# A transformer layer with a mixture of experts on eight cores: 84 copied weight blocks, a split second norm, and a reordered first projection

## The diff under test

There are five parts. (1) Six of an expert's eight pairs of gate and up blocks are copied to `wbf`, 84 blocks in place of 112; the other two pairs are loaded as f32 with a cast in the expert stage. The copies are issued in heads 0 to 11. (2) The second norm's features are moved out of PSUM half by VectorE and half by ScalarE. (3) Chunks of the shared expert alternate between two pairs of PSUM banks. (4) `x` is loaded through five buffers in place of three. (5) The K and Q projections of head 0 are summed in six PSUM banks at once, by groups of four feature chunks, each group after its own modulation vectors; their weights are loaded at the start, and the first V weights before the last two groups.

```diff
-    xl = [at(f"xl{i}", O_Z + i * 8 * KB, 2048, F32) for i in range(3)]
+    xl = [at(f"xl{i}", (O_Z, O_Z + 8 * KB, O_Z + 16 * KB, O_R + 16 * KB, O_R + 24 * KB)[i], 2048, F32) for i in range(5)]
...
+    s_kq0 = [DSem(P, f"s_kq0_{i}") for i in range(2)]
+    kq0_ld = [P.dma(G, pb[2 + i][:, :], (d_wk, d_wq)[i][0, :, :], s_kq0[i]) for i in range(2)]
     for j in order:
         ring.want(mod_srcs(j))
...
-        if i >= 2 and i % 2 == 1 and i // 2 - 1 < 8:
-            run_all(gen_mod(order[i // 2 - 1], ring))
+        if i in (5, 8, 11, 14):
+            run_all(gen_mod(order[(i - 5) // 3], ring))
...
+    kq_ps = [sc[:, q * 512:(q + 1) * 512] for q in range(4)] + [trf[:, :], pz[:, :]]
...
+    def kq_group(g):
+        for u in range(6):
+            w = 0 if u < 4 else 1
+            for dc in range(4 * g, 4 * g + 4):
...
+                kq_tok[u] = P.op(T, lambda t, u=u, w=w, dc=dc, mvg=mvg: t.matmul(
+                    kq_ps[u], pb[2 + w][:, dc * 128:(dc + 1) * 128], mvg, start=(dc == 0), stop=(dc == DC - 1)),
+                    [kq0_ld[w], hT_mod[dc]] + ([sc_free[u]] if g == 0 and u < 4 else []), inc=(dc % 4 == 3))
+
+    for g in range(4):
+        if g == 2:
+            wv_load(0)
+        if g >= 2:
+            run_all(gen_mod(g, ring))
+            run_all(gen_mod(4 + g, ring))
+        modulate(g)
+        kq_group(g)
...
-    run_all(gen_K(0))
-    run_all(gen_Q(0))
     run_all(gen_V(0, range(8)))
...
+                if half == 0:
+                    sc_free[0] = h2_ev[l] = P.op(V, lambda v, dc=dc, dst=dst, src=src: v.tensor_scalar(
+                        dst, src, modc[:, 48 + dc:49 + dc], modc[:, 32 + dc:33 + dc], ALU.mult, ALU.add), w)
+                else:
+                    sc_free[1] = h2_es[l] = P.op(S, lambda s, dc=dc, dst=dst, src=src: s.activation(
+                        dst, src, AF.Identity, scale=modc[:, 48 + dc:49 + dc], bias=modc[:, 32 + dc:33 + dc]), w)
...
-    casts = [(e, hc, w) for e in range(1, NE) for hc in range(HC) for w in range(2)]
+    NCAST = 6
+    casts = [(e, hc, w) for e in range(1, NE) for hc in range(NCAST) for w in range(2)]
...
-            if h < 14 and it[0] == "T" and it[1:] != (0, 0):
+            if h < 12 and it[0] == "T" and it[1:] != (0, 0):
                 cast_some(1 if it[1] < 3 or it[2] % 2 == 0 else 0)
...
-        if h == 13:
+        if h == 11:
             cast_some(len(casts))
...
-                if i == 0:
+                if i == 0 or hc >= NCAST:
                     usrc += [d_wg[i, hc, :, :], d_wu[i, hc, :, :]]
...
+        first = sh_n[0] % 2 == 0
+        sh_n[0] += 1
+        ps = [sc[:, 1024:1536], sc[:, 1536:2048]] if first else dn[0:2]
+        fr = gu_free if first else dn_free
```

More of the change, by code:

```diff
@@ L252, in build_nc @@
     d_y = nc.dram_tensor("yd", [NE * 1024, D], F32)
-    d_wb = nc.dram_tensor("wbf", [NE - 1, 2 * HC, 128, DC * 128], BF16)
+    d_wb = nc.dram_tensor("wbf", [NE - 1, 12, 128, DC * 128], BF16)
     d_out = nc.dram_tensor("out", [LC, 128, D], F32, kind="ExternalOutput")
@@ L477, in ln_b, with wv_load @@
                                               scale=rs[i][:, 0:1]), [b] + list(waits))
-    s_x = [DSem(P, f"s_x{i}") for i in range(3)]
-    x_free = [None] * 3
+    wv_sem = [[DSem(P, f"s_wv{i}_{k}") for k in range(2)] for i in range(2)]
+    wv_ld = {}
+    wv_free = [None, None]
+    def wv_load(g):
+        i = g % 2
+        wv_ld[g] = [P.dma(G, wvb[i][k][:, :], d_wv[g, k, :, :], wv_sem[i][k], [wv_free[i]]) for k in range(2)]
+    s_x = [DSem(P, f"s_x{i}") for i in range(5)]
+    x_free = [None] * 5
     n1_free = [None] * 2
@@ L489, in x_load @@
     def x_load(s):
-        i = s % 3
+        i = s % 5
         loads[s] = P.dma(Y, xl[i][:, :], d_ximg[s, :, :], s_x[i], [x_free[i]])
-    for s in range(3):
+    for s in range(5):
         x_load(s)
@@ L501, in fr_b @@
         nts[s] = t
-        x_free[s % 3] = t
-        if s + 3 < TC:
-            x_load(s + 3)
+        x_free[s % 5] = t
+        if s + 5 < TC:
+            x_load(s + 5)
     hT_evs = []
@@ L527, in build_nc @@
         if i < TC:
-            ctxs[i] = ln_a(xl[i % 3], [loads[i]])
+            ctxs[i] = ln_a(xl[i % 5], [loads[i]])
         if 0 <= i - 1 < TC:
@@ L532, in build_nc @@
             fr_c(i - 2)
-        if i >= 2 and i % 2 == 1 and i // 2 - 1 < 8:
-            run_all(gen_mod(order[i // 2 - 1], ring))
-    assert len([j for j in order if j in mod_done]) == 8
-    mod_last = max((mod_done[j] for j in order), key=lambda t: t[1])
+        if i in (5, 8, 11, 14):
+            run_all(gen_mod(order[(i - 5) // 3], ring))
     hT_v = [t for t in hT_evs if t[0] is P.sem[V]][-1]
@@ L539, in build_nc, with modulate @@
     hT_mod = []
[L540 to L544, removed]
+    kq_ps = [sc[:, q * 512:(q + 1) * 512] for q in range(4)] + [trf[:, :], pz[:, :]]
+    kq_tok = {}
+    def modulate(g):
+        for dc in range(4 * g, 4 * g + 4):
+            hT_mod.append(P.op(V, lambda v, dc=dc: v.tensor_scalar(
+                hT[:, dc * 2048:(dc + 1) * 2048], hT[:, dc * 2048:(dc + 1) * 2048],
+                modc[:, 16 + dc:17 + dc], modc[:, dc:dc + 1], ALU.mult, ALU.add),
+                [mod_done[g], mod_done[4 + g], hT_v, hT_s]))
+    def kq_group(g):
+        for u in range(6):
+            w = 0 if u < 4 else 1
+            for dc in range(4 * g, 4 * g + 4):
+                if w == 0:
+                    mvg = hT[:, dc * 2048 + u * 512:dc * 2048 + (u + 1) * 512]
+                else:
+                    mvg = bass.AP(hT, dc * 2048 + (u - 4) * 1024, [[DC * 2048, 128], [256, 4], [1, 128]])
+                kq_tok[u] = P.op(T, lambda t, u=u, w=w, dc=dc, mvg=mvg: t.matmul(
[9 more added lines that the diff above has]
+        kq_group(g)
     kt, qt, vtk = {}, {}, {}
@@ L550, in build_nc @@
     z_last = {}
[L551 to L557, removed]
     def gen_K(h):
@@ L567, in gen_K @@
                     start=(dc == 0), stop=(dc == DC - 1)),
-                    [ld, pj_free[b], hT_mod[dc]] if dc == 0 or h == 0 else (), inc=(dc == DC - 1))
+                    [ld, pj_free[b]] if dc == 0 else (), inc=(dc == DC - 1))
                 yield 1.0
@@ L611, in gen_V @@
                     wv_load(g + 2)
+    for u in range(6):
+        if u < 4:
+            kt[0] = sc_free[u] = P.op(S, lambda s, u=u: s.activation(
+                kb[0][:, u * 512:(u + 1) * 512], kq_ps[u], AF.Copy), [kq_tok[u]])
+        else:
+            qt[0] = P.op(S, lambda s, u=u: s.activation(
+                qb[0][:, (u - 4) * 512:(u - 3) * 512], kq_ps[u], AF.Copy, scale=SCALE), [kq_tok[u]])
     mods_of = {h: [[8, 9, 10, 11, 12, 13, 14, 15][h]] for h in range(8)}
@@ L627, in slot_units @@
         return u
-    ring.want([d_wk[0, :, :], d_wq[0, :, :]])
     for h in range(NH):
         ring.want(slot_units(h))
-    wv_load(0)
     wv_load(1)
@@ L643, in slot_gens @@
             yield from gen_mod(j, ring, ga_b if j < 12 else gb_b)
-    pb_free = {(i, k): t_tab0 if i == 0 else None for i in range(4) for k in (False, True)}
+    pb_free = {(i, k): t_tab0 if i == 0 else kq_tok[5] for i in range(4) for k in (False, True)}
     pt_free = [None] * 3
     pt_rot = [0]
-    tr_free = [None]
-    pz_free = [None, None]
+    tr_free = [qt[0]]
+    pz_free = [qt[0], qt[0]]
     col_free = [None] * 8
@@ L836, in build_nc @@
     h2_ev = {}
+    h2_es = {}
     trf_tok = [None]
@@ L858, in c_c @@
                 dc = half * 8 + k
[L859 to L863, removed]
+                dst = h2[:, h0 + dc * 128:h0 + (dc + 1) * 128]
+                src = sc_bf[:, half * 1024 + k * 128:half * 1024 + (k + 1) * 128]
+                w = [tp, mod_done[15], mod_done[19], pe_att, act_att] if k == 0 else ()
+                if half == 0:
+                    sc_free[0] = h2_ev[l] = P.op(V, lambda v, dc=dc, dst=dst, src=src: v.tensor_scalar(
+                        dst, src, modc[:, 48 + dc:49 + dc], modc[:, 32 + dc:33 + dc], ALU.mult, ALU.add), w)
+                else:
+                    sc_free[1] = h2_es[l] = P.op(S, lambda s, dc=dc, dst=dst, src=src: s.activation(
+                        dst, src, AF.Identity, scale=modc[:, 48 + dc:49 + dc], bias=modc[:, 32 + dc:33 + dc]), w)
         n2_free[l % 2] = tp
@@ L870, in c_d @@
                 gsew[:, dc * 9:dc * 9 + 9], start=(dc == 0), stop=(dc == DC - 1)),
-                [h2_ev[l], tr_free[0]] if dc == 0 else (), inc=(dc == DC - 1))
-    casts = [(e, hc, w) for e in range(1, NE) for hc in range(HC) for w in range(2)]
+                [h2_ev[l], h2_es[l], tr_free[0]] if dc == 0 else (), inc=(dc == DC - 1))
+    NCAST = 6
+    casts = [(e, hc, w) for e in range(1, NE) for hc in range(NCAST) for w in range(2)]
     s_cast = [DSem(P, f"s_cast{e}") for e in range(1, NE)]
@@ L972, in build_nc @@
     gu_free = [sc_free[2], sc_free[3]]
+    dn = [pj[:, 0:512], pj[:, 512:1024], pz[:, :]]
+    dn_free = []
+    sh_n = [0]
+    sh_act = [None]
     def sh_half(c, half, bufs):
+        first = sh_n[0] % 2 == 0
+        sh_n[0] += 1
```

(16 more changed lines are left out.)

## What the kernel has to compute

```python
mod = (_silu(c) @ wmod).reshape(4, 6, 1, -1)
sa, ca, ga, sb, cb, gb = (mod[:, i] for i in range(6))
...
h = _layernorm(x) * (1 + ca) + sa          # x: 4 x 2048 x 2048, f32
q, k, v = (einsum('bsd,hed->bhse', h, W) for W in (W_Q, W_K, W_V))
scores = where(causal, -1e9, einsum('bhse,bhme->bhsm', q, k) * scale)
z = einsum('bhsm,bhme->bhse', softmax(scores), v)
x = x + ga * einsum('bhse,hde->bsd', z, W_O)
h = _layernorm(x) * (1 + cb) + sb
ew, ei = top_k(h @ gate_w.T, 2)            # 8 experts
routed = sum over the two of softmax(ew) * (silu(h @ w_gate) * (h @ w_up)) @ w_down
shared = silu(h @ sh_gate.T) * (h @ sh_up.T) @ sh_down.T
x = x + gb * (routed + sigmoid(h @ se_gate_w.T) * shared)
```

## Where the time went without the edit

| | |
|---|---|
| median of three runs (lowest, highest) | 2188.47 us (2170.3, 2200.26) |
| the profiled execution: time, span | 2178.58 us, 2177.0 us |
| TensorE matmul (PE) busy | 1904.2 us (87%) |
| VectorE (DVE) busy | 773.2 us (36%) |
| ScalarE (ACT) busy | 454.6 us (21%) |
| GpSimd (POOL) busy | 330.1 us (15%) |
| moved by DMA, mean rate | 374.39 MB, 172 GB/s |
| HBM read, written | 539.61 MB, 101.32 MB |
| chain that ended last | PE 72%, DMA 12%, DVE 8%, issue 3% |

### Its profile

How to read it: one execution, slowest core, us unless ns; L and a number is a source line. 1 busy time by engine, 2 the same in 40 slices (tenths; PEclk the granted TensorE clock), 3 DMA queues, 4 the chain that set the end, 5 groups by cost and what they waited for, 6 DMA issues and landing times.

```text
span 2177.0 us, 30371 instructions; the slowest of 8 cores (2156.4 to 2177.0 us)
## 1 busy us (share of the span) xinstructions
PE 1904.2 (87%) x11971; PEld 1109.3 (51%) x11971; DVE 773.2 (36%) x1445; ACT 454.6 (21%) x692; POOL 330.1 (15%) x577
## 2 busy tenths in 40 slices
PE   2459899999999999993737888999999999999698
PEld 1225556666666666661413444556556556655243
DVE  3532344444444444442514662111111111110077
ACT  2331322222232222220201111010111111111011
POOL 1110110111111111111200013222212211211121
PEclk9678888999999999996859999999999999999899
DMA  9996489999999999999998466889889999989976
GB/s 215 229 207 99 68 108 142 118 135 128 141 130 130 137 132 133 135 131 131 131 156 190 154 162 113 152 196 201 244 205 232 243 228 232 220 246 184 227 262 250
DMA packets 84946, 374.39 MB, mean 172 GB/s; under 512 B 14144, under 2 KB 14784, under 8 KB 74816
## 3 DMA queue, kind: packets, MB, share of 16 engines
q0 software_dynamic: 67520, 296.03, 80.0%
q1 hardware_dynamic: 17280, 76.34, 10.3%
HBM read 539.61 MB, written 101.32 MB: 294 GB/s over the span
## 4 chain that ended last, share of the span: by engine, by line
PE 72%; DMA 12%; DVE 8%; issue 3%; another core or an unknown queue 2%; ACT 2%; POOL 0%; DVEq 0%; SPq 0%; ACTq 0%; POOLq 0%
PE sc L1159 12%; PE sc L978 10%; PE pj L598 10%; PE pj L564 9%; PE pj L580 5%; PE pj L1183 5%; DMA rA<-wmod 4%; PE pj L816 4%; PE pj L419 3%; PE sc L666 3%; PE pz L738 3%; DMA gy<-yd,slots 3%; PE pz L1183 2%; DMA xl<-ximg 2%
## 5 line engine op out<-in xcount | busy, mean ns | idle before, releaser
L1159 PE MATMUL sc<-xgT,rD 128*128 128x320 bf16 x2048 | 281.0, 300 | 1.3 <-DVE xgT L1131 1.3
L564 PE MATMUL pj<-hT,rA 128*128 128x512 bf16 x1024 | 247.7, 394 | 6.4 <-DVE hT L541 2.8
L598 PE MATMUL pj<-wv,hT 128*128 128x256 bf16 x2048 | 251.6, 278 | 0.0
L676 ACT ACTIVATE pb<-sc,negm 128x2048 bf16<-128x2048 f32 (+7 forms) x128 | 155.4, 1218 | 445.5 <-DVE negm L673 210.0
L1159 PEld LDWEIGHTS sc<-xgT,rD 128*128 128x128 bf16 x2048 | 200.9, 98 | 81.2 <-issue 1.4
L673 DVE TENSOR_REDUCE negm<-sc 128x1 f32<-128x2048 f32 (+7 forms) x128 | 169.2, 1353 | 195.2 <-PE sc L669 190.7
L978 PE MATMUL sc<-h,rD 128*128 128x512 bf16 x1024 | 227.1, 384 | 10.9 <-ACT acts L986 7.1
L598 PEld LDWEIGHTS pj<-wv,hT 128*128 128x128 bf16 x2048 | 200.4, 100 | 29.4 <-issue 1.2
L816 PE MATMUL pj<-wo,zp 128*128 128x512 bf16 x512 | 125.6, 402 | 56.2 <-DMA wo<-wo 45.4
L722 DVE COPY pt<-trf 128x1024 bf16<-128x1024 bf16 (+1 forms) x160 | 102.0, 637 | 192.3 <-PE trf L714 192.3
L978 PEld LDWEIGHTS sc<-h,rD 128*128 128x128 bf16 x1024 | 100.1, 99 | 132.5 <-issue 16.8
(11 more groups left out here) (134 smaller groups left out, 2032.8 us busy)
## 6 DMA issues: line engine op xcount, KB each, us to landing
rD<-wbf POOLq DMA_DIRECT2D x112, 512.0 KB, 13.8
rA<-wmod POOLq DMA_DIRECT2D x96, 512.0 KB, 24.8
rD<-wd POOLq DMA_DIRECT2D x64, 512.0 KB, 15.9
wbf<-wg POOLq DMA_DIRECT2D x56, 512.0 KB, 34.5
wbf<-wu POOLq DMA_DIRECT2D x56, 512.0 KB, 34.3
xl<-ximg SPq DMA_DIRECT2D x16, 1024.0 KB, 11.4
yd<-yp SPq DMA_DIRECT2D x32, 512.0 KB, 8.5
rA<-wk POOLq DMA_DIRECT2D x16, 512.0 KB, 19.5
```

What stands on the lines that cost most here:

```text
L564: tm = P.op(T, lambda t, dc=dc, b=b, q=q: t.matmul(pj[:, b * 512:(b + 1) * 512], buf[:, dc * 128:(dc + 1) * 128], hT[:, dc * 2048 + q * 51 ...
L598: tm = P.op(T, lambda t, dc=dc, b=b, k=k, c0=c0: t.matmul(pj[:, b * 512 + k * 256:b * 512 + (k + 1) * 256], hT[:, c0:c0 + 128], wvb[i][dc ...
L676: ex = P.op(S, lambda s: s.activation(pb[i][:, p0:p0 + n], sc[:, c0:c0 + n], AF.Exp, bias=negm[:, l:l + 1], accum_out=lsum[:, l:l + 1]), [ ...
L1159: tm = P.op(T, lambda t, dc=dc, buf=buf, w=w: t.matmul(sc[:, 1024 + w * 512:1024 + w * 512 + CAP], buf[:, dc * 128:(dc + 1) * 128], xT[:, ...
```

## On the chip

Faster: a run takes 3.5% less time than it did.

The changed kernel takes 2109.14 us (median of four runs, 2099.86 to 2109.95), the kernel before 2183.57 us beside it (2170.3 to 2200.26). The ratio is 0.9646, with a 95% interval of 0.9571 to 0.972: faster by 74 us. The profiled execution took 2108.56 us, and its slowest core, core 5, spans 2107.0 us.

A forecast was written before the change was run, and what follows sets the result against it. The prediction took the late attention heads to be bound by transfers, with full DMA engines. Its terms, 50 (late heads) + 10 (front) + 13 (norm and shared expert) - 5 (experts) = 68 us, took 2188 to 2120 us, range 2080 to 2160.

The forecast's parts named there:

- Late heads: Late attention heads, 1000 to 1150 us: of 76 us of TensorE idle, 50 come back, the clock included.
- the flush of the last 14 copies: After head 13, 14 blocks of 0.52 MB at 137 GB/s hold the GpSimd queue about 54 us before the last heads' weights.
- the claim that their wait stays: After the late heads, the output weights' load still waits for the last Q projection, so that part of the idle stays.
- The strongest way to end slower: Expert stage: 28 f32 blocks add 65 us against some 35 of slack, late stall stays: about 2205 us; over 2% slower: 0.02.
- Front: K and Q of head 0: 22 us less behind the modulation vectors, less up to 13 us of delay; 10 us net gain.
- only a quarter of K and Q would follow the last vector: Front, head 0: about 7.4 us follows the vectors in place of 22.44 + 7.07 us, 22 us less.
- the 13 us bound on the delay of the vectors: Front: four weight blocks loaded earlier, 2.1 MB at 161 GB/s, delay the modulation vectors by up to 13 us.
- Second norm and shared chunks: After attention: the 1.88 us wait about five times and the shared expert's 4.16 us wait two or three times, 13 us gained.
- Expert stage: Expert stage: 28 blocks come as f32 at a DMA share of 0.93, TensorE busy 197.57 of 200 us; 5 us charged.
- The slack of 7%: Expert stage: the DMA share is 0.93; the case for ending slower put the slack at some 35 us.
- The rival's "twice a copied block": Expert stage, in the slower case: an f32 block costs twice a copied one, 28 add 14.7 MB, 65 us; over 2% slower: 0.02.

## Review

### Why the prediction was right in its total, and not in its terms

The forecast was 2120 us (2080 to 2160), 68 us less than before, with 0.78 on faster by over 2%. Measured were 2109.14 us against 2183.57: 74 us less, ratio 0.9646 (0.9571 to 0.972). The total holds, but only because the errors of its terms cancel.

**The main cause is the number of copies.** The kernel before copies 112 blocks of expert weights to bf16 behind attention, and that fills the DMA engines (share 1.00 to 1.02 from 500 us to 1100 us), so that the last heads and the output projection starve for weights. With 84 copies and nothing else changed, the stretch from the first scores to the second norm is 72.5 us shorter, the expert stage 19.9 us longer, and the kernel takes 2134.63 us beside 2174.38, ratio 0.981 (0.9777 to 0.9842). The rest lies in the output projection (11.7 us shorter) and the stretch behind it (14.0 us shorter), which the copies alone left as they were within 1 us; it belongs to the second norm's split and the alternating banks.

**Late heads: right place, wrong mechanism, too small.** The prediction charged the flush of the last 14 copies, issued in one go ahead of the last heads' weights: 54 us of queue, of which 50 would come back. That step failed. On the slowest core before, TensorE's waits for weights in the late heads (33.7 us, the longest 24.55 us) were over at 1024.71 us, and the flush was issued from 1027.64 us on; behind it stood only the output weights and those of the shared expert. What the flush delays is the output projection, whose wait the prediction kept. With all 112 copies issued evenly and no flush, TensorE's wait for the output weights fell to 5.6 us, but the one for modulation weights in the late heads was 44.3 us, in the 200 us from 500 us on TensorE fell from 196.07 to 181.73 busy us, and the kernel took 2197.98 us beside 2174.38, ratio 1.0112 (1.0094 to 1.0131). With 84 copies spread through the same heads as before, last scores came at 1050.2 us, as with 84 in fewer heads (1052.7; before 1115.5). What counts is the sum of the transfers. Its size is in the page's queue line: from the kernel before (80.0% of 2177.0 us, 1742 us) to the changed kernel with every block of experts 1 to 7 read from a copy (75.4% of 2068.9 us, 1560 us) only 28 copies go away, 182 us or 6.5 us each, an estimate from two cores' packet times. The even issue gives about the same from another side: one copy more per head made a head 7.6 us longer (60.0 us in place of 52.4). The prediction had 3.9 us for one and counted only half of the 28. TensorE's path got 72 to 74 of those 182 us.

**Output weights: the claim that their wait stays was wrong.** Their load still waits for the last Q projection, but no flushed copies stand ahead of it any more: time to landing fell from 76.5 to 31.9 us, and TensorE's wait for them from 45.4 to 4.3 us on the slowest core (42.6 to 45.9 us before and 4.3 to 9.3 after over all eight). This is where the flush had its cost. The strongest way to end slower rested on that wait staying, and fell with it.

**Front: +10 us forecast, 4 us lost.** That only a quarter of K and Q would follow the last vector was right (9 us, at a granted clock of 0.71 between 190 and 200 us). The step that failed is the 13 us bound on the delay of the vectors, which priced only the four blocks loaded ahead of them: their last weights were used at 184 us in place of 160. The reason left out was the order of the ring. Only four of eight vectors are computed in the norm's loop, the six buffers stay full until TensorE has done two groups of K and Q, and the DMA share falls to 0.10 from 140 to 150 us. Some 10 us of stall and 12 to 13 for the four blocks add up to 22 or 23 of the 24 us, an estimate; no run separates them. With all eight vectors back in the loop the last is done at 168 us in place of 186, but K and Q stand behind it for 24 us, and the kernel takes 2109.79 us, no less than 2109.14. The overlap and the delay cancel each other; the front part as a whole brought nothing.

**Second norm and shared chunks: 13 us forecast, about 26 measured.** The output projection went from 88.7 to 77.0 us, close to the five or six waits of 1.88 us that were counted. The stretch behind it went from 105.6 to 91.6 us; there two or three waits of 4 us were counted, and the slowest core had three, of 4.16, 3.76 and 2.99 us, while core 0 had one of 6.79 us besides. The waits that the prediction counted add up to 18 us or more, and it took only 13 without a reason. With all shared chunks back in one pair of banks the stretch is 98.7 us (the kernel 2119.45 us beside 2180.88), so about half of the 14 us is the banks'. The output projection kept its 77 us there, so its gain and the other half are put down to the split norm, by elimination: no run has the split alone.

**Expert stage: 5 us charged, 24 paid.** The mis-sized term is the price of a block that is loaded as f32 and cast. With all blocks read as bf16 (the missing ones replaced by copies of others, so the result is not the layer's) the stage is 542.7 us as before the change, against 567.0, and the kernel takes 2074.93 us beside 2174.38 (0.955, 0.9523 to 0.9576). The DMA engines' time for this stage on core 5 is 0.91 of 575 us against 0.85 of 543: about 61 us more, 2.2 us for each of 28 blocks (by the queue line, 78.2% of 2107.0 us less 75.4% of 2068.9, it is 3.1). The slack of 7% that I trusted, some 40 us, could not hold that, all the more since the four f32 blocks of an expert stand in a row ahead of eight down blocks that are cast as well: the new wait is TensorE's for the down weights, 17.2 us in 400. The rival's "twice a copied block" was the better guess of price; it was wrong in taking the late stall as given.

The price is also uneven between neighbouring cores. In the five profiled kernels that load these 28 blocks as f32, cores 0 and 1, 2 and 3, 4 and 5, 6 and 7 never took the same time for the stage: in all 20 pairs the core that entered it later, by its own time, took longer (555.3 against 571.5 us on cores 1 and 0 of the changed kernel; 552.5 to 562.6 against 564.6 to 579.3 over all pairs), and with every block as bf16 all eight took 542.3 to 543.7 us. So the slowest core pays about 32 us, not 24. No run shows what makes the later one wait.

A likely reason for the price is that f32 blocks are read whole. HBM reads fall by 14.7 MB when 28 of them come from copies (524.93 to 510.25 MB), which is 0.52 MB for each, so a cast block reads 1.05 MB and lands 0.52. In 170 to 180 us, where the changed kernel loads only such blocks, 172 GB/s land at a share of 1.06; reads are then about 344 GB/s, an estimate from these rows. The Trainium skill, "DMA: Bandwidth & Descriptors", section "Specifications", gives an HBM limit of about 358 GB/s per core; the rate worked out here lies just under it, and no run shows whether that limit or the engines bind. The same page, section "SWDGE vs HWDGE vs iDMA", says that a DMA that casts can only be issued by GpSimd. The trace fits: every issue of weights, 512 KB each, is on POOLq, so copies and loads stand in one order there; no run issues a cast elsewhere.

### What to carry to other kernels

Before charging a background transfer by its place in a queue, add up the engine time of all of them against the DMA share of the stages that carry them: where the share was 1.0 here, moving copies changed who waited (5.6 in place of 45.4 us for the output weights, and the kernel 24 us slower), and only fewer of them helped. Check also what stands behind a burst in the queue: a wait that ends before the burst is issued is not its work. A block copied to a smaller type pays when the copy fits into spare DMA time; beyond that it is a trade between two stages, here 72 us won for 20 to 24 lost with 28 blocks, and the number of copies is the knob. When a loop that consumes a prefetch ring is made to consume later, look for the stretch in which the ring is full and the DMA share falls: it can give back all that the overlap brought.

### What the runs showed that I had not expected

A copy from HBM to HBM with a cast took about 6.5 us of the DMA engines for 0.52 MB landed (182 us for 28, an estimate), against about 3 us for a cast load (0.52 MB at the 172 GB/s of the loads before 180 us). The two measures of a cast load don't agree, 3 us by its rate at the front and 2.2 to 3.1 us more than a copied block by difference in the expert stage; which part of that is contention among the cores stays open. Taking away a flush made the kernel slower by 24 us, because the flush had used DMA time that nothing else used. And the expert stage lost TensorE time at a mean DMA share of 0.92: the mean hides that the share is 0.99 to 1.04 from 1456 to 1516 us, while cast blocks stand in a row and TensorE comes to wait for the last of them, and 0.27 from 1526 to 1536 us.
